# A transformer block in fp16 pieces on one core: W_o's scale and its four split units made in the first batch, beside the last contexts

**Profile.** One profiled execution on the slowest core, in us unless ns is written; L12 is line 12 of the kernel. 1 busy time (PEld: TensorE's weight loads), 2 busy tenths in 40 slices (PEclk: granted clock), 3 DMA queues, 4 the chain that ended last, 5 costly groups with the idle time before them and its releaser, 6 DMA issues.

```text
span 1106.7 us, 19870 instructions
## 1 busy us (share of the span) xinstructions
PE 1077.2 (97%) x7356; PEld 609.3 (55%) x7356; DVE 862.7 (78%) x1623; ACT 776.5 (70%) x1486; POOL 520.9 (47%) x915
## 2 busy tenths in 40 slices
PE   4999999999999999999999999999999999999998
PEld 3565664348544584446734476445854468444773
DVE  6986986898757986689867997579874898668974
ACT  4797993479825888269863798458982688727984
POOL 2035361474716637265443745256371563626533
PEclk9999999999999999999999999999999999999999
DMA  9494003930139102481027510393013910256101
GB/s 322 163 99 95 1 18 71 115 88 28 22 58 148 53 2 40 71 129 39 2 40 100 101 39 4 66 108 84 21 30 53 158 39 2 41 81 82 39 16 64
DMA packets 87553, 75.68 MB, mean 68 GB/s; under 512 B 44704, under 2 KB 69280, under 8 KB 86944
## 3 DMA queue, kind: packets, MB, share of 16 engines
q1 hardware_dynamic: 87456, 74.41, 37.0%
HBM read 31.98 MB, written 8.40 MB: 36 GB/s over the span
## 4 chain that ended last, share of the span: by engine, by line
PE 84%; ACT 6%; DVE 4%; POOL 3%; issue 1%; DMA 1%; SPq 0%; POOLq 0%; DVEq 0%
PE banks L462 22%; PE banks L597 19%; PE banks L638 16%; PE banks L576 6%; PE banks L717 6%; PE banks L479 5%; PE banks L698 4%; ACT arena L924 3%; PE banks L583 2%; POOL arena L1453 2%; ACT banks L904 2%; PE banks L496 1%; PE banks L433 1%; DMA v_sb<-in_L_attn_Wv_dram 1%; DVE mix L1210 1%
## 5 line engine op out<-in xcount | busy, mean ns | idle before, releaser
L904 ACT ACTIVATE banks<-banks,mix,scl 128x384 f32<-128x384 f32 (+2 forms) x384 | 248.4, 649 | 19.0 <-POOL mix L1428 14.0
L638 PE MATMUL banks<-proj_ones,arena 128*128 128x257 f16 (+1 forms) x1792 | 241.3, 272 | 0.0
L1210 DVE TENSOR_REDUCE mix<-banks 128x1 f32<-128x512 f32 (+3 forms) x352 | 215.8, 638 | 27.5 <-PE banks L583 23.8
L597 PE MATMUL banks<-xT,fcT 128*128 128x512 f16 x1024 | 227.7, 379 | 1.9 <-ACT xh_buf L862 1.4
L638 PEld LDWEIGHTS banks<-proj_ones,arena 128*128 128x128 f16 x1792 | 166.4, 97 | 39.2
L1419 POOL TENSOR_TENSOR xh_buf<-xh_buf 128x512 f32<-128x512 f32 x120 | 152.3, 1269 | 67.7 <-ACT xh_buf L862 66.5
L462 PE MATMUL banks<-xT,qkT 128*128 128x512 f16 x768 | 169.9, 382 | 2.3 <-DVE arena L1180 2.3
L924 ACT ACTIVATE arena<-banks,scl 128x1280 f32<-128x1280 f32 x128 | 162.9, 1330 | 12.9 <-PE banks L698 9.3
L597 PEld LDWEIGHTS banks<-xT,fcT 128*128 128x128 f16 x1024 | 98.6, 98 | 120.7 <-ACT xh_buf L862 5.6
L1428 POOL TENSOR_SCALAR mix<-mix,scl 128x1 f32<-128x1 f32 (+1 forms) x288 | 76.5, 266 | 172.8 <-DVE mix L1210 171.4
L867 ACT ACTIVATE banks<-banks,scl 128x512 f32<-128x512 f32 x128 | 84.8, 662 | 76.4 <-PE banks L597 75.2
(11 more groups left out here) (162 smaller groups left out, 1366.6 us busy)
## 6 DMA issues: line engine op xcount, KB each, us to landing
stacks<-xh_buf SPq DMA_DIRECT2D x96, 128.0 KB, 5.2
stacks<-split_buf SPq DMA_DIRECT2D x96, 128.0 KB, 7.6
out_dram<-arena SPq DMA_DIRECT2D x32, 256.0 KB, 2.0
xr_buf<-in_L_attn_x_dram SPq DMA_DIRECT2D x7, 1024.0 KB, 10.4
resid<-in_L_attn_x_dram SPq DMA_DIRECT2D x28, 256.0 KB, 5.1
stacks<-in_L_ffn_w_fc_dram SPq DMA_DIRECT2D x1, 4096.0 KB, 25.4
arena<-in_L_ffn_w_proj_dram SPq DMA_DIRECT2D x1, 4096.0 KB, 14.5
mix<-norm_row SPq DMA_DIRECT2D x8, 256.0 KB, 4.6
```

Source lines behind the costliest of these rows:

```text
L597: mm = pe.matmul(banks[:, UP_BANKS[f % NUB], :], fcT[:, c, f * P:(f + 1) * P], xT[:, part, c, :], start=(c == 0 and part == 0), stop=(c == ...
L638: mm = pe.matmul(banks[:, DOWN_BANKS[h], 0:cols.stop - cols.start], hid[:, part, f, t * P:(t + 1) * P], proj_ones[:, f, cols], start=(f == ...
L904: mm = nc.scalar.activation(block, block, ACT.Exp, scale=col(EXP_SCALE), bias=exp_bias[:, i, h0 + k:h0 + k + 1], accum_out=row_sum[:, i, h ...
L1210: nc.vector.tensor_reduce(row_max[:, i, h0:h0 + n], scores_of(r), AX_X, ALU.max).then_inc(max_ready, 1)
```

**Old kernel.**

| what | value |
|---|---|
| time, median of 3 runs (range) | 1108.53 us (1108.52 to 1109.94) |
| the profiled execution: its own time, its span | 1108.46 us, 1106.7 us |
| busy, of the span: PE, DVE, ACT, POOL | 97%, 78%, 70%, 47% |
| batch 1: first q/k matmul to first out-projection matmul | 182.42 to 207.49 us, 25.07 us |
| batch 2: the same stretch | 317.72 to 338.44 us, 20.72 us |
| batch 1: issue of the DMA that spreads the norm row | 181.09 us |
| the same DMA, issue to landing, 8 times | 3.9 to 4.9 us, median 4.6 us |

**Computes.**

```python
# x: (8, 512, 512); Wq, Wk, Wv, Wo: (512, 512); w_fc: (2048, 512); w_proj: (512, 2048)
xn = layernorm(x)
q, k, v = heads(xn @ Wq.T), heads(xn @ Wk.T), heads(xn @ Wv.T)      # 16 heads of 32
q, k = rope(q), rope(k)
s = (softmax(causal(q @ k.T / sqrt(32))) @ v) @ Wo.T
h = gelu(bitlinear(xn, w_fc))            # ternary weights
g = silu(bitlinear(h, w_proj))
out = x + s * g
```

**Modification.** In batch 0, `out_weights` runs on VectorE ahead of the last of the four groups of contexts, and makes all four units of W_o at once. TensorE spreads the largest magnitude in the last round of batch 0, behind the second tile of v and ahead of most of the last group's context matmuls, into the bank of the third group once VectorE has copied that out. In batch 1 `out_weights` and the two units between the rope sums are gone, and the rope rows of batch 1 are made at the end of batch 0's body, where all later batches make theirs.

```diff
@@ -548,8 +548,6 @@
                         for u in TURNS_AFTER_QK[2 * pair + half] if first else []:
                             turn_weights(u, u + 1)
-                        if b == 1 and (pair, half) == (0, 0):
-                            spread_largest(3, 3, 6)
                         if first and (pair, half) == (1, 1):
                             add_magnitudes(0)
@@ -738,6 +736,9 @@
                         if g == NG and not last and k < V_AHEAD:
                             v_tile(b + 1, k)
+                        if g == NG and first and k == 1:
+                            pe.wait_ge(ctx_lo, 3)
+                            spread_largest(3, 3, 6)
                     if g > 0:
                         weigh(g - 1, NT - 1)
@@ -1008,7 +1009,7 @@
                 dve.wait_ge(ffn_step, 7)
-                for u in ou[:2]:
+                for u in ou:
                     split_weights(u)
@@ -1165,9 +1166,6 @@
             def body(b, first=False, last=False):
-                if b == 1:
-                    out_weights()
-                    rope_rows(1)
                 dve.wait_ge(rope_row_ready, b * 2 + 2)
@@ -1189,8 +1187,6 @@
                                                 op).then_inc(rope_sum_ready, 1)
-                    for u in ou[2:] if b == 1 and pair == 0 else []:
-                        split_weights(u)
                     if pair == 0 and first:
                         total_magnitudes(0)
@@ -1314,6 +1310,8 @@
                             finish_gate(t)
+                    if g == 3 and first:
+                        out_weights()
                     finish_context(g)
                     if g == 2 and first:
                         largest(3)
@@ -1326,7 +1324,7 @@
                     finish_gate(t)
-                if not first and not last:
+                if not last:
                     rope_rows(b + 1)
```

**Effect.** New time over old: 0.9958, so close to no change.

| | before | after |
|---|---|---|
| median of 6 runs (range) | 1108.62 us (1108.26 to 1109.94) | 1104.43 us (1103.25 to 1105.95) |
| span of the profiled execution | 1106.7 us | 1102.7 us |
| batch 1, first q/k matmul to first out-projection matmul | 182.42 to 207.49, 25.07 us | 182.70 to 203.42, 20.72 us |

The ratio of the times is 0.9958, with a 95% interval of 0.9944 to 0.9972: faster by 0.28 to 0.56%. The out-projection starts 4.07 us earlier and the span is 4.0 us shorter, so the whole gain is made in this one place and nothing behind it gives any back.

What follows compares the result with a forecast made beforehand. TensorE was taken to bound the kernel, except for one batch 1 wait on VectorE's rope products. Removing the wait and the slower clock behind it, 2.27 + 1.7 = 4.0 us, gave 1104.5 us, range 1103.3 to 1106.2.

Steps and rivals of the forecast that it cites:

- The sum: Batch 1's q/k stretch: gain is the wait plus the clock, 2.27 + 1.7 = 4.0 us, giving 1104.5 us.
- The clock term: Batch 1, 6.9 us behind TensorE's wait before pair 3: clock 0.75 lost about 0.25 x 6.9 = 1.7 us.
- VectorE's order: End of batch 0 into batch 1: spread 176.2, units 182.1, gates 186.1, rope rows 187.4, products 190.4; VectorE in time.
- The landing of the norm row: Before batch 1's rope rows: the spread row of norms lands near 185.7 and does not hold.
- the work moves into the 4.21 us in which VectorE waited for the last contexts: Batch 0's end: W_o's scale and four units, about 6 us, move into VectorE's 4.21 us wait, ending near 182.1.
- The other side: W_o's turning DMAs delay the norm row 5 us or more; time about 1108.5 us; chances same 0.06, slower 0.02.
- The price of this way: With the norm row late, pair 0's products end near 194.5, TensorE waits, the clock falls again; about 1108.5 us.
- VectorE's work for W_o as a whole: Batch 1: 4.25 us idle for the spread maximum, scale and two units until 188.99, two units between products made VectorE late.

Runs made afterwards that it cites:

- the last experiment: Kernel before plus early spread and no units between the rope products, scale and all four units behind batch 0's gates: 1104.48 us, ratio 0.9956 to before.

**Why the prediction was right.**

**The cause.** In batch 1 of the kernel before, TensorE stood idle for 2.27 us ahead of the last quarter of q and k, because VectorE was late with the rope products of the second quarter, whose banks that last quarter writes, and TensorE's granted clock was 0.75 in the 6.9 us behind. With the change the wait is gone and the clock stays at 1.00: the stretch from the first q/k matmul to the first out-projection matmul fell from 25.07 to 20.72 us, and the time by 4.19 us, from 1108.62 to 1104.43 us. When a wait was put back into the changed kernel, by five reductions on VectorE that nothing reads, TensorE waited 2.62 us, the clock fell to 0.79, the stretch was 24.93 us and the time that of the kernel before (ratio 1.0003, 0.9983 to 1.0024).

**The sum.** The prediction added the wait and the clock, 2.27 + 1.7 = 4.0 us, and gave 1104.5 us; measured 1104.43. The timelines show the two terms apart: the 2.27 us are gone, and the last 24 matmuls of q and k take 5.35 in place of 7.04 us. With four idle reductions put into the changed kernel, the wait was 1.69 us and the clock 1.00, so the stretch grew by 1.87 us, all of it wait. With five it grew by 4.21 us, of which 24 matmuls at 6.77 in place of 5.35 us are the clock's part, 1.42 us. The 0.3 us that the spread matmuls take only moved: q and k start 0.28 us later, and the out-projection starts 4.07 us earlier.

The clock term is a reading of one launch, and the fall does not come each time. One fall as in the profile lowers the mean clock of a whole launch by about 0.0015 (an estimate: 1.7 of 1107 us), to 0.998 in the profiled launch. Of seven other launches of the kernel before, run beside the last experiment, two had a mean of 1.000, so the clock cannot have fallen there for so long. They took 1108.72 and 1109.43 us, and the five at 0.998 took 1108.59 to 1109.94 us. A gain of 1.7 us does not show in these times; why, no profile shows. The interval of the ratio allows a gain of 3.1 to 6.2 us, so the agreement of the sum to 0.1 us is in part luck.

**What a mean clock of 0.75 is.** It is two levels in one stretch, as the windows view of the kernel before shows behind the wait (its third number from the end is the granted clock):

```profile
201.20:204.20 3.00, 3.00 (x9) 1.06 (x7) 2.96 (x6) 1.22 (x2) 2.19 (x2) 0.50 1.06 147
204.60:207.50 2.90, 2.90 (x16) 1.28 (x14) 1.20 (x2) 2.19 (x3) 1.51 (x2) 1.00 1.14 118
```

The 24 matmuls took 7.04 us behind the wait and 5.35 us without one, 1.69 us more, which is a quarter of 6.9. The Trainium skill, "TensorE: Matmul & The Clock Gate", section "What's actually happening", has only two states, 1.2 GHz when idle or cold and 2.4 GHz when busy, and none between them. The trace agrees, with 0.50 and 1.00 in these two windows.

**VectorE's order.** The prediction had the spread at 176.2, scale and four units done at 182.1, contexts and gates at 186.1, rope rows at 187.4, and the rope products of the first quarter of q and k at 190.4. Measured were 176.18, 182.1, about 185.9, 187.85 and 190.7. Two steps missed. The landing of the norm row, the row from which the rope rows are made, was put near 185.7 and said not to hold VectorE up, while VectorE waited 0.64 us for it, until 186.56. It cost nothing, since the products were wanted only at about 193. And the prediction said that the work moves into the 4.21 us in which VectorE waited for the last contexts. By its own time for the spread, 176.2, only 1.2 us of that wait were left, as it ended at 177.37. The work of 5.92 us fits because the contexts and gates behind it slide 4.7 us later, into the 4.25 us in which VectorE had waited for the late spread.

**The other side.** The prediction's way to no gain, turns of W_o that delay the norm row by 5 us, came at most in a small measure: in batch 1 the row's transfer took 5.7 us from issue (180.87) to landing, where the same transfer took 4.7 before. With the first turn issued 2.9 us behind the row's transfer in place of 1.3 us (the spread early, the four units behind the gates) it took 4.5 us. That speaks for the turns as the cause of about 1 us, but no run was made for it, and the transfer took 5.2 us on another chip with the first turn 5.9 us behind it. The price of this way was not right either: a row 5 us late would leave products at 194.5 and a wait of about 1.5 us, and a wait of 1.69 us measured here left the clock at 1.00. So it would have cost some 1.5 to 1.7 us (an estimate from these two numbers) and not the whole gain.

**Which part of the change did it.** The prediction named VectorE's work for W_o as a whole. The runs split it. With only the spread of the maximum moved into batch 0, the stretch was 21.97 us, so 3.10 of the 4.35 us come from moving this one matmul pair: the scale no longer waits 4.25 us for it. Of these 3.10 us, 1.19 are a shorter wait of TensorE (1.08 in place of 2.27 us), 1.69 are the clock, which stayed at 1.00 behind the shorter wait, and about 0.2 are the pair's own time, which leaves the stretch. With only the two units taken from between the rope products, the stretch was 24.84 us, and the wait, 2.04 us, stood ahead of the third quarter of q and k instead of the fourth. With both, and the scale and all four units still behind the gates of batch 0, it was 20.72 us and 0.9956 of the time before (0.9939 to 0.9973), as with the whole change. The place beside the last contexts therefore adds nothing measurable; it only has the first rope products ready 0.4 us sooner (7.96 in place of 8.40 us behind the first q/k matmul). One thing stays open: the kernel with only the units moved had a time ratio of 0.9976 (0.996 to 0.9993), more than its 0.23 us of stretch explains, on a chip where the runs of before spread over 10 us.

**What to carry to other kernels.**

When a fast engine waits for a slow one, follow the slow one back to its own idle time: here VectorE was late because it had itself waited 4.25 us for a pair of TensorE matmuls of 0.3 us that stood too late in TensorE's order. Move that small operation first; it brought 3.1 of the 4.35 us, before any of the larger work was moved, though more than half of that (1.69 us) came because the wait that was left cost no clock. Price a wait of TensorE by the matmuls behind it as well: three waits of 2.0 to 2.6 us cost another 1.4 to 1.7 us here, while waits of 1.08 and 1.69 us, and one of 2.65 us elsewhere in the kernel, cost nothing more.

**What the runs showed of the hardware.**

- A wait of TensorE of 1.08 or 1.69 us in this stretch left the granted clock at 1.00; waits of 2.04, 2.27 and 2.62 us were followed by a granted clock of 0.75, 0.75 and 0.79 over the next 6.9 us. I had expected the clock to fall at 1.1 us already. The length of a wait alone does not decide it: in batch 6 of the kernel with only the units moved, a wait of 2.65 us left the clock at 1.00 over the next 6.9 us, and in batch 6 of the kernel with only the spread moved one of 2.81 us was followed by 0.75. The DMA share in the three slow stretches of batch 1 was 0.25, 1.07 and 0.44, and it was 1.16 in one of the kernel after whose clock was 1.00, so the clock does not follow the share of the transfers.
- Two VectorE instructions took twice and nearly three times as long (1.52 for 0.75 us, 1.37 for 0.48 us) while GpSimd ran, and GpSimd's own work took longer too. In the kernel before, timelines of DVE and of POOL:

```profile
194.55 1.52 DVE L958 SCALAR_TENSOR_TENSOR arena<-split_buf,scl,arena 128x512 f16<-128x512 f32 x1
196.00 1.37 DVE L956 TENSOR_SCALAR arena<-split_buf,scl 128x512 f16<-128x512 f32 x1
```

```profile
194.25 2.84 POOL L1413 TENSOR_TENSOR xh_buf<-xr_buf,xh_buf 128x512 f16<-128x512 f32 x2 [23.36 <-ACT xh_buf L834]
```

  The same two take 0.75 and 0.48 us elsewhere. The GpSimd pair takes 2.27 us at 202.01 us of the same kernel, beside VectorE's rope products, which keep their 2.48 us for four. So not every pair of instructions disturbs each other, and the two units between the rope products cost (1.52 - 0.75) + (1.37 - 0.48) = 1.66 us more than the same units elsewhere. The Trainium skill, "SBUF — State Buffer", section "SBUF: two separate sides", has a GpSimd instruction and some forms of VectorE instruction (two inputs in SBUF, or a mode that uses both ports) share one pair of ports, which the first to start holds for its whole instruction while the other blocks. The trace agrees with its 1.52 and 1.37 us. In the kernel with only the spread moved this excess is more than the wait that was left: these two instructions took 1.53 and 1.37 us again, 1.67 us of excess ahead of a wait of 1.08 us. That the wait would be gone without it is worked out, not tested.
- The transfer that spreads the norm row was issued between 180.81 and 182.75 us in the seven kernels, and in batch 1 it took 4.5 to 5.7 us to land. Where it came latest (182.75, in the kernel with only the spread moved), VectorE waited 2.84 us for it. It sets the earliest rope rows, so the slack of any order of VectorE's work here is that much smaller.
